# A windowed-attention layer: two score triangles in one square, and four banks for the first group's projections

## Chip, cores and metric

The kernel runs on all 8 cores of one Trainium2 chip. The time is that of the slowest core, in device microseconds, for one execution of the whole program. The kernel before took 549.8 us, the median of three runs (548.71 to 569.85).

## The reference, cut

Two post-norm transformer layers on x of 4 x 512 x 512, in float32.

```python
x = layernorm(x + L0_attn(x))   # 32 query heads in 8 groups, head dim 128, RoPE, window of 128
x = layernorm(x + L0_ffn(x))    # silu-gated, 512 wide
x = layernorm(x + L1_attn(x))   # 32 heads of 16, ALiBi, causal
x = layernorm(x + L1_ffn(x))
...
allowed = (j <= i) & (j > i - SLIDING_WINDOW)          # L0_attn
scores = jnp.where(allowed, scores * sm_scale, neg)
attn = jax.nn.softmax(scores, axis=-1)
out = jnp.einsum('bhgqs,bshd->bqhgd', attn, v)
return out @ wo
```

A query sees its own position and the 127 before it. For a block of 128 queries these are a triangle in the block of keys of the same tokens (not later than the query) and a triangle in the block of keys just before (within the window). Together the two have exactly 128 allowed scores in each row.

## The kernel before, in words

Two cores share a batch element. In the first layer each computes all 512 tokens, as TT = 4 tiles of 128; in the second layer each has its own 256 of them as queries. Every float32 product is made of three matmuls of reduced precision (`three`, lines 484 to 486): both operands are split into a rounded high part and a low part that is the rest, and high x high, low x high and high x low are summed in PSUM. So every operand is made twice: a copy that rounds ("high") and a subtraction ("low"). GpSimd splits the weights so (lines 393, 395); SyncE's queue loads them.

Each engine has a program written out by hand, with semaphores between them; the order of the work is the order of the calls. The first layer's attention runs in steps n = 0 to 8. Step n interleaves the front of group n (a key, a value and four query projections, scores, softmax, transposes for four heads) with the back of group n - 1 (probabilities times values, `pv`; output projection, `wo_tile`). PSUM's eight banks are four pairs: A for projections, S for scores, T for transposes, O for outputs.

One head h of a group goes through these steps:

- A query projection fills a bank of A (`project`, 12 matmuls of 512 columns). ScalarE copies its halves crosswise to `work` (`swap`, line 1027, two copies of 64x512). VectorE makes `rotate` (lines 1347 to 1349, three operations of 512 columns). ScalarE rounds the result to the high part (q_hl, `high`), and VectorE subtracts it for the low part (q_hl at line 1326, `rot_low`, called q_l below).
- TensorE's `scores(h)`: per query block, 256 columns against the key block before and its own (block 0: only its own, 128). Two blocks share a bank of S.
- VectorE's `mask` (line 1372): per block one custom operation of 256 columns reads S, adds a table, writes to `probs` in SBUF and gives the row's maximum (negated) as `negmax`. That frees the bank.
- ScalarE's `exps` (line 1067) over `probs`, with row sums. Heads 0, 1 and 3 are scaled by VectorE (`normalise`: a reciprocal and four operations of line 1395), head 2 by ScalarE (`scale_probs`, line 1077).
- TensorE's `transposes(h)` (line 622): seven blocks of 128x128 (two of each query block, one of block 0) into both banks of T, four and three.
- ScalarE rounds these out of T (pT_hl, `pT_high`: 512 and 384 columns), VectorE subtracts (`pT_low`, line 1326, the same two pieces, one input in PSUM and one in SBUF).
- TensorE's `pv` into O, a copy and subtraction of that (aT_h, aT_l), then `wo_tile`, whose result VectorE adds to `xn` (`accumulate`, line 1428).

Value projections are copied to `work` and transposed back through T[0] (`v_transposes`, four blocks; `v_high`, `v_low`).

The banks in group 0: the key projection uses A[0], queries 0, 1 and 3 use A[1] and query 2 A[0], and the value A[0] (`Q_BANK`, line 516; `k_bank`, line 518). A query projection into A[1] therefore waits until VectorE has read the one before. Group 1's key goes to O[1].

Two points of a group are used as marks below. E is the start of the value transposes, right behind the fourth head's query projection on TensorE. s3 is the start of `scores(3)`, the fourth head's. Between them TensorE has `v_transposes`, `scores(2)`, `wo_tile(2)`, `transposes(1)` and `wo_tile(3)`; from s3 it goes on with `pv(0)`, `transposes(2)` and the next group.

Of the kernel before, what the change touches and what calls it, by code (L numbers as in the profile page):

```python
# [15 lines left out]
P = 128  # L16
# [35 lines left out]
def build(nc, x, xT, weights, b12, b12_rows, battn, bias_rows, rope, mask0, rel, ident, headscale, out):  # L52
# [3 lines left out]
    with ctx:  # L56
# [51 lines left out]
        probs = probs_all[:, :].rearrange("p (a i k) -> p a i k", i=4, k=256)  # L108
        cos_t, sin_t = tables[:, 0:SEQ], tables[:, SEQ:2 * SEQ]
        mask_t = tables[:, 2 * SEQ:3 * SEQ].rearrange("p (a k) -> p a k", a=2)  # L110
# [17 lines left out]
        A, S, T, O = bank[0:2], bank[2:4], bank[4:6], bank[6:8]  # L128
        SC = bank[2], bank[3], bank[0], bank[1]
# [28 lines left out]
        s_s_free = [sem(f"score_bank_free{i}") for i in range(2)]  # L158
        s_t = [sem(f"transpose_bank_full{i}") for i in range(2)]
        s_t_free = [sem(f"transpose_bank_free{i}") for i in range(2)]  # L160
# [10 lines left out]
        s_v = sem("v_ready")  # L171
        s_masked = sem("scores_masked")
        s_exp = sem("exp_done")
        s_recip = sem("third_head_reciprocals_ready")
        s_p = sem("probs_ready")
        s_pT_h = sem("pT_high_done")
# [98 lines left out]

        def slope(H):

            return float(SLOPES[H])
# [35 lines left out]
        def _(sp):  # L314
# [31 lines left out]
            sp.dma_start(mask_t, mask0).then_inc(s_mask, 16)  # L346
# [18 lines left out]
            sp.wait_ge(s_masked, 16 * GROUPS)  # L365
# [18 lines left out]
        def _(pool):  # L384
# [40 lines left out]
            for name, _, _ in LOADS[EARLY:LOAD_NO["query1"]]:  # L425
                if name[0] in "kqo" and name[-1] in "234567" and len(name) <= 3:

                    g = int(name[-1]) - 2
                    if name[0] == "k":
                        pool.wait_ge(s_a[0], 3 * g + 2)  # L430
                    elif name[0] == "q":
                        pool.wait_ge(s_a[1], 3 * g + 3)
                    else:
                        pool.wait_ge(s_o[1], 4 * g + 4)
                elif name in ("up0a", "up0b"):

                    pool.wait_ge(s_a[1], 3 * (LAST - (name == "up0a")) + 3)
                elif name == "down0":
                    pool.wait_ge(s_o[1], 4 * (LAST - 1) + 4)
                elif name == "key1":  # L440
                    pool.wait_ge(s_a[0], 3 * LAST + 2)
# [60 lines left out]
        def own_tokens(part, c):  # L502

            return part[:, c, :].rearrange("p (y a s) -> p y a s", y=2, a=4)[:, :, 0:4:3, :]
# [18 lines left out]
        T_BLOCKS = [[(0, 0), (1, 0), (1, 1), (2, 1)], [(2, 2), (3, 2), (3, 3)]]  # L523

        @block.tensor
        def _(pe):
# [42 lines left out]
            def l0_step(n):  # L569
# [8 lines left out]
                def k(n):  # L578
                    weight_half_ready(f"kv{n}", 0)
                    if n != 1:  # L580
                        after(pe, s_a_free[0], 3 * n)
                    project(k_bank(n)[:, :], f"kv{n}", P, 0, all_tokens, x_chunk if n == 0 else None).then_inc(s_a[0], 1)

                def v(n):
                    after(pe, s_a_free[0], 3 * n + (n != 1))
                    weight_half_ready(f"kv{n}", 1)
                    project(A[0][:, :], f"kv{n}", P, HC * P, all_tokens).then_inc(s_a[0], 1)

                def q(n, h):
# [4 lines left out]
                    b, use = Q_BANK[h]  # L594
                    after(pe, s_a_free[b], 3 * n + use)
# [17 lines left out]

                def transposes(n, h):
# [3 lines left out]
                    for b in range(2):  # L618
                        after(pe, s_t_free[b], (5 * n + h + (h > 0)) if b == 0 else (4 * n + h))
                        for k, (i, j) in enumerate(T_BLOCKS[b]):  # L620
                            c0 = (j - i + 1) * P
                            last = nc.tensor.transpose(T[b][:, k * P:(k + 1) * P],  # L622
                                                       probs[:, h % 2, i, c0:c0 + P], ident_t[:, :])
                        last.then_inc(s_t[b], 1)

                def v_transposes():
                    pe.wait_ge(s_vT, n + 1)
                    after(pe, s_t_free[0], 5 * n + 1)
                    for t in range(TT):
                        last = nc.tensor.transpose(T[0][:, t * P:(t + 1) * P], work[:, 4, t * P:(t + 1) * P],  # L630
                                                   ident_t[:, :])
                    last.then_inc(s_t[0], 1)

                def pv(n, h):
                    b, p = h % 2, n % 2
                    pe.wait_ge(s_pT, 4 * n + h + 1)
                    if h == 0:
                        pe.wait_ge(s_v, n + 1)
                    after(pe, s_o_free[b], 4 * n + h // 2)
# [29 lines left out]
                def wo_chunk(c):  # L669
                    if c == 0:  # L670
                        weights_ready(f"o{n1}")
                        for b in range(2):

                            pe.wait_ge(s_a_free[b], 3 * GROUPS)
                            pe.wait_ge(s_s_free[b], 4 * GROUPS)
# [4 lines left out]
                if front and n != 1:  # L680
                    k(n)
                if n == 1:

                    pe.wait_ge(s_a_free[0], 3 + 1)
                if back:
                    pv(n1, 1)
                if front and n != 1:
                    q(n, 0)
                if back:
                    if not front:  # L690
                        wo_chunk(0)
                        for t in HALF_TILES[1]:
                            wo_last(t, (0,))
                    transposes(n1, 3)
                    pv(n1, 2)
                if front and n > 1:
                    v(n)
                if front:
                    q(n, 1)
                if back:  # L700
                    if not front:
                        wo_chunk(1)
                    pv(n1, 3)
                if front:
                    scores(0)
                    if not back:
                        v(n)
                    q(n, 2)
# [1178 lines left out]
```

## Time and profile before

| | us | share of the span |
|---|---|---|
| median of three runs | 549.8 | |
| the profiled execution | 547.06 | |
| its span, slowest core (all: 539.8 to 545.1) | 545.1 | |
| TensorE busy | 506.1 | 93% |
| VectorE busy | 423.5 | 78% |
| GpSimd busy | 301.8 | 55% |
| ScalarE busy | 290.4 | 53% |
| chain that ended last: TensorE, VectorE, ScalarE | | 60%, 25%, 7% |

The span goes from the first to the last instruction that the profiler recorded on the slowest core; the execution's own time lies 2.0 around it. Mean granted TensorE clocks of the cores are 0.974 to 0.985 of full speed. A group of rows is named by line, engine and operation; "DVE" is VectorE, "ACT" ScalarE, "POOL" GpSimd, "PE" TensorE. In a timeline each row has the start in us from the start of the span and then the duration. TensorE's matmuls are pipelined, so that the distance between starts says more than a duration.

### The profile page before, as it was taken

How to read it: one execution, taken by the hardware profiler on the slowest of the kernel's cores; microseconds unless marked ns; L12 is line 12 of the kernel's file. 1: busy time of each engine (PE TensorE's matmuls, PEld its weight loads, DVE VectorE, ACT ScalarE, POOL GpSimd, SP SyncE). 2: the span in 40 equal slices, each digit the busy share in tenths (PEclk: the TensorE clock that was granted, in tenths of full speed). 3: DMA queues.
4: the chain of work that ended last, by engine and by line, in shares of the span. 5: the costliest groups of instructions: out<-in, count | busy, mean ns of one | idle time of the engine just before them, and what ended most of it. 6: DMA issues, size and time to landing. Idle time of an engine off the chain costs nothing.

```text
span 545.1 us, 9858 instructions; the slowest of 8 cores (539.8 to 545.1 us)
## 1 busy us (share of the span) xinstructions
PE 506.1 (93%) x3336; PEld 433.3 (79%) x3336; DVE 423.5 (78%) x1057; ACT 290.4 (53%) x751; POOL 301.8 (55%) x490
## 2 busy tenths in 40 slices
PE   3787799999999999999999999997999998999793
PEld 2566688888888888888888888886998986777672
DVE  2555689888888888888887888878879559888585
ACT  3455853755756655656565555550212348887410
POOL 0679798992961970971860770696955849211010
PEclk9798799999999999999999999998999999999998
DMA  7255422321221221212130130133041323000001
GB/s 154 96 173 155 114 78 82 112 78 40 90 71 35 78 65 53 77 40 78 43 114 2 38 115 3 39 104 110 2 132 42 104 72 109 9 3 1 2 2 38
DMA packets 13010, 37.55 MB, mean 69 GB/s; under 512 B 1824, under 2 KB 1952, under 8 KB 12832
## 3 DMA queue, kind: packets, MB, share of 16 engines
q1 hardware_dynamic: 12960, 36.91, 22.6%
q8 instruction: 27, 0.44, 0.4%
q14 instruction: 23, 0.19, 0.1%
HBM read 36.38 MB, written 0.52 MB: 68 GB/s over the span
## 4 chain that ended last, share of the span: by engine, by line
PE 60%; DVE 25%; ACT 7%; issue 5%; DMA 2%; DVEq 0%; SPq 0%; ACTq 0%
PE bank L484 15%; PE bank L485 15%; PE bank L486 15%; PE bank L841 4%; DVE probs L1372 4%; PE bank L827 3%; PE bank L622 3%; DVE probs L1395 3%; DVE work L1349 2%; DVE work L1347 2%; ACT work L1027 2%; DMA stage<-in_w_q 2%; DVE work L1348 2%; PE bank L867 2%; ACT probs L1067 2%
## 5 line engine op out<-in xcount | busy, mean ns | idle before, releaser
L393 POOL CAST wq_h<-stage 128x256 fp32r<-128x256 f32 x92 | 44.2, 480 | 103.9 <-PE bank L486 92.6
L484 PE MATMUL bank<-xT_h,wq_h 128*128 128x512 f32 (+1 forms) x200 | 73.7, 368 | 9.8 <-DVE work L1347 5.1
L395 POOL TENSOR_TENSOR wo_l<-stage,wo_h 128x256 fp32r<-128x256 f32 x96 | 76.1, 792 | 7.7
L1027 ACT ACTIVATE work<-bank 64x512 f32<-64x512 f32 (+3 forms) x105 | 60.8, 580 | 33.0 <-PE bank L486 23.9
L395 POOL TENSOR_TENSOR wq_l<-stage,wq_h 128x256 fp32r<-128x256 f32 x92 | 73.7, 801 | 7.4
L485 PE MATMUL bank<-xT_l,wq_h 128*128 128x512 f32 (+1 forms) x200 | 72.7, 363 | 0.0
L486 PE MATMUL bank<-xT_h,wq_l 128*128 128x512 f32 (+1 forms) x200 | 72.3, 362 | 0.0
L1067 ACT ACTIVATE probs<-probs,negmax 128x256 f32<-128x256 f32 (+1 forms) x128 | 60.4, 477 | 10.9 <-DVE negmax L1372 9.9
L484 PE MATMUL bank<-wo_h,aT_h 128*128 128x512 f32 x152 | 61.4, 404 | 0.8 <-DVE aT_l L1326 0.8
L486 PE MATMUL bank<-wo_h,aT_l 128*128 128x512 f32 x152 | 59.5, 391 | 0.0
L485 PE MATMUL bank<-wo_l,aT_h 128*128 128x512 f32 x152 | 59.3, 390 | 0.0
L1027 ACT ACTIVATE q_hl<-work 128x512 fp32r<-128x512 f32 x32 | 20.2, 633 | 70.2 <-DVE work L1349 70.2
L1372 DVE CUSTOM_DVE_ANT_0 probs<-bank,tables 128x256 f32<-128x256 f32 (+1 forms) x128 | 44.7, 386 | 14.7 <-DVE negmax L1372 7.2
L484 PEld LDWEIGHTS bank<-xT_h,wq_h 128*128 128x128 f32 x200 | 39.3, 197 | 16.2 <-issue 8.4
L393 POOL CAST wo_h<-stage 128x256 fp32r<-128x256 f32 x96 | 43.8, 457 | 7.4 <-PE bank L486 6.9
L486 PEld LDWEIGHTS bank<-xT_h,wq_l 128*128 128x128 f32 x200 | 39.5, 197 | 5.8
L484 PE MATMUL bank<-xT_h,wkv_h 128*128 128x512 f32 (+1 forms) x96 | 36.1, 376 | 7.7 <-DVE xT_l L1326 7.7
L485 PEld LDWEIGHTS bank<-xT_l,wq_h 128*128 128x128 f32 x200 | 39.4, 197 | 4.8
L395 POOL TENSOR_TENSOR wkv_l<-stage,wkv_h 128x256 fp32r<-128x256 f32 x46 | 39.1, 850 | 3.7
L484 PE MATMUL bank<-pT_hl,v_hl 128*128 128x256 f32 (+1 forms) x128 | 36.5, 285 | 3.4 <-DVE work L1347 3.4
L1347 DVE TENSOR_TENSOR work<-bank,tables 128x512 f32<-128x512 f32 x40 | 27.6, 691 | 14.4 <-ACT work L1027 12.2
L1326 DVE TENSOR_TENSOR pT_hl<-bank,pT_hl 128x512 fp32r<-128x512 f32 x64 | 36.6, 612 | 1.3
(160 smaller groups left out, 1419.8 us busy)
## 6 DMA issues: line engine op xcount, KB each, us to landing
stage<-in_w_o SPq DMA_DIRECT2D x16, 512.0 KB, 3.6
stage<-in_w_q SPq DMA_DIRECT2D x14, 512.0 KB, 4.0
stage<-in_w_kv SPq DMA_DIRECT2D x16, 256.0 KB, 2.8
stage<-in_w_down SPq DMA_DIRECT2D x4, 512.0 KB, 3.5
probs<-in_xT SPq DMA_DIRECT2D x4, 256.0 KB, 5.7
stage<-in_w_q SPq DMA_DIRECT2D x4, 256.0 KB, 9.0
xn<-in_x SPq DMA_DIRECT2D x1, 1024.0 KB, 7.8
stage<-in_w_up0a SPq DMA_DIRECT2D x2, 512.0 KB, 3.8
```

The source lines that it names most:

```text
L393: nc.gpsimd.tensor_copy(w_h[key][:, piece], raw).then_inc(s_high, 1)
L395: last = nc.gpsimd.tensor_tensor(w_l[key][:, piece], raw, word(w_h[key][:, piece]), ALU.subtract)
L484: nc.tensor.matmul(out_ap, ah, bh, start=first, stop=False, skip_group_check=skip)
L485: nc.tensor.matmul(out_ap, ah, bl, start=False, stop=False, skip_group_check=skip)
L486: return nc.tensor.matmul(out_ap, al, bh, start=False, stop=last, skip_group_check=skip)
L622: last = nc.tensor.transpose(T[b][:, k * P:(k + 1) * P], probs[:, h % 2, i, c0:c0 + P], ident_t[:, :])
L841: last = nc.tensor.transpose(T[u % 2][:, j * P:(j + 1) * P], probs_ring[u % RING][:, j * P:(j + 1) * P], ident_t[:, :])
L1027: return nc.scalar.activation(dst, src, ACT.Copy)
L1067: nc.scalar.activation(probs[:, h % 2, i, lo:256], probs[:, h % 2, i, lo:256], ACT.Exp, bias=negmax[:, col:col + 1], scale=-1.0, accum_out ...
L1326: return nc.vector.tensor_tensor(dst, src, word(high), ALU.subtract)
L1347: nc.vector.tensor_tensor(rot, src[:, :], cos_t, ALU.mult).then_inc(s_a_free[b], 1)
L1372: nc.vector.tensor_tensor_reduce(out=probs[:, h % 2, i, lo:256], in0=S[i // 2][:, (i % 2) * 256 + lo:(i % 2) * 256 + 256], in1=mask_t[:, i ...
```

## The change

*Triangles.* The tokens are ordered so that all tiles have one local order, and one table of which key is later than the query serves every block. `merge(h)` takes the place of `mask`: within the bank of S, a predicated copy writes the older block's triangle over the disallowed part of the block's own square, for two query blocks at once, and a maximum over 128 columns gives `negmax`. Block 0's older square is set to a large negative number once. `exps` read 128 columns of each block out of PSUM, and they free the bank. `scale_probs` on ScalarE serves all heads; VectorE makes only the reciprocals (`invert_sums`). `transposes` are four per head, into one bank of T. `pT_mask` on VectorE then takes the two triangles apart again: two masked copies, of 512 and 384 columns, from PSUM to a buffer in SBUF (`pT_raw`, in `ring`). `pT_high` (ScalarE, 896 columns) and `pT_low` (VectorE, 896 columns) both read that buffer. The scale of the scores is folded into the rope tables.

*Banks of group 0.* Its key goes to O[1] and its value to O[0]; its queries take A[1], A[0], A[1], A[0].

*Order.* The calls of every engine are written out anew. TensorE: `v(0)` moves behind the last query projection of group 0, and `transposes(0)` behind `wo_tile(1)`.

```diff
-        Q_BANK = ((1, 0), (1, 1), (0, 2), (1, 2))
+        def q_at(n, h):
+            if n == 0:
+                return ((1, 0), (0, 0), (1, 1), (0, 1))[h]
+            return ((1, 0), (1, 1), (0, 2 - (n == 1)), (1, 2))[h]
         def k_bank(n):
-            return O[1] if n == 1 else A[0]
+            return O[1] if n < 2 else A[0]
...
+                        nc.vector.copy_predicated(S_pair[b][:, :, 1, :],
+                                                  older_t.bitcast(i32).unsqueeze(1).to_broadcast([P, 2, P]),
+                                                  S_pair[b][:, :, 0, :]).then_inc(s_merged, 1)
...
+                        nc.vector.tensor_reduce(negmax[:, col:col + 2], S_pair[b][:, :, 1, :], mybir.AxisListType.X, ALU.max,
+                                                negate=True).then_inc(s_masked, 1)
...
-                            after(pe, s_s_free[i // 2], 4 * n + h)
+                            after(pe, s_exp, 4 * (4 * n + h - 1) + i + 2)
...
+                    nc.vector.tensor_tensor(raw[:, :, 0, :], blocks, same_T.unsqueeze(1).to_broadcast([P, TT, P]), ALU.mult)
+                    nc.vector.tensor_tensor(raw[:, 0:TT - 1, 1, :], blocks[:, 1:, :],
+                                            older_T.unsqueeze(1).to_broadcast([P, TT - 1, P]), ALU.mult).then_inc(s_pT_raw, 1)
...
+                    low(pT_l[:, h % 2, :].rearrange("p (j k) -> p j k", k=P),
+                        pT_raw[:, h % 2].rearrange("p j d k -> p (j d) k")[:, 0:7, :],
+                        pT_h[:, h % 2, :].rearrange("p (j k) -> p j k", k=P)).then_inc(s_pT, 1)
```

VectorE's queue in a middle group, from head 0's transposed probabilities to the fourth head's low part, before:

```order
L1326 TENSOR_TENSOR pT_hl<-bank,pT_hl 128x512
L1326 TENSOR_TENSOR pT_hl<-bank,pT_hl 128x384
L1428 TENSOR_TENSOR xn<-bank,xn 128x512
L1391 RECIPROCAL recips<-sums 128x4
L1395 TENSOR_SCALAR probs<-probs,recips 128x128
L1395 TENSOR_SCALAR probs<-probs,recips 128x256 x3
L1428 TENSOR_TENSOR xn<-bank,xn 128x512
L1326 TENSOR_TENSOR v_hl<-bank,v_hl 128x512
L1347 TENSOR_TENSOR work<-bank,tables 128x512
L1348 TENSOR_TENSOR work<-work,tables 128x512
L1349 TENSOR_TENSOR work<-work 128x512
```

Half of the third head's `mask` follows there, and then the fourth head's q_hl. The same stretch of VectorE's queue in the changed kernel, from the subtraction of head 0 (L1388, pT_hl) to the fourth head's q_hl:

```order
L1388 TENSOR_TENSOR pT_hl<-ring,pT_hl 128x896
L1448 RECIPROCAL recips<-sums 128x4
L1485 TENSOR_TENSOR xn<-bank,xn 128x512
L1436 COPY_PREDICATED bank<-tables,bank 128x2x128 x2
L1442 TENSOR_REDUCE negmax<-bank 128x2 x2
L1388 TENSOR_TENSOR v_hl<-bank,v_hl 128x512
L1413 TENSOR_TENSOR work<-bank,tables 128x512
L1415 TENSOR_TENSOR work<-work,tables 128x512
L1416 TENSOR_TENSOR work<-work 128x512
L1448 RECIPROCAL recips<-sums 128x4
L1388 TENSOR_TENSOR q_hl<-work,q_hl 128x512
```

The four scalings (L1395) are gone from VectorE, one `accumulate` (xn) has moved out of the stretch, all of the third head's `merge` (L1436, L1442) now stands ahead of v_hl and the rotation, and pT_hl reads `ring` in SBUF. On ScalarE the same stretch, from the second head's exponentials, was:

```order
L1027 ACTIVATE pT_hl<-bank 128x512
L1027 ACTIVATE pT_hl<-bank 128x384
L1067 ACTIVATE probs,sums<-probs,negmax 128x128
L1067 ACTIVATE probs,sums<-probs,negmax 128x256 x3
L1027 ACTIVATE work<-bank 64x512 x2
L1027 ACTIVATE v_hl<-bank 128x512
L1027 ACTIVATE q_hl<-work 128x512
```

In the changed kernel it is:

```order
L1116 ACTIVATE probs,sums<-bank,negmax 128x128 x4
L1070 ACTIVATE work<-bank 64x512 x2
L1070 ACTIVATE pT_hl<-ring 128x896
L1070 ACTIVATE v_hl<-bank 128x512
L1126 ACTIVATE probs<-probs,recips 128x128 x4
L1116 ACTIVATE probs,sums<-bank,negmax 128x128 x4
L1070 ACTIVATE q_hl<-work 128x512
```

The rounding of head 0's transposed probabilities (pT_hl) has moved behind the second head's exponentials and the fourth head's swap (64x512), and the second head's scaling and the third head's exponentials now stand ahead of the fourth head's q_hl.

## Rows read from the trace of the kernel before

**Rows 1.** Page, busy tenths in 40 equal slices of the span: TensorE, VectorE.

```profile
PE   3787799999999999999999999997999998999793
...
DVE  2555689888888888888887888878879559888585
```

**Rows 2.** Timeline of PE, fourth head's first score matmul: start us, us.

```profile
97.60 0.33 PE L484 MATMUL bank<-k_hl,q_hl 128*128 128x128 f32 x1
...
268.31 0.22 PE L484 MATMUL bank<-k_hl,q_hl 128*128 128x128 f32 x1
...
353.28 0.22 PE L484 MATMUL bank<-k_hl,q_hl 128*128 128x128 f32 x1
```

**Rows 3.** Timeline of PE, transposes of one group and what follows them.

```profile
260.18 0.60 PE L630 MATMUL bank<-ident_t,work 128*128 128x128 f32 x4
260.54 0.31 PE L484 MATMUL bank<-k_hl,q_hl 128*128 128x128 f32 x1
...
264.78 0.92 PE L622 MATMUL bank<-ident_t,probs 128*128 128x128 f32 x7
265.46 0.47 PE L484 MATMUL bank<-wo_h,aT_h 128*128 128x512 f32 x1
```

**Rows 4.** Timeline of ACT after the fourth head's query projection.

```profile
260.38 1.20 ACT L1027 ACTIVATE work<-bank 64x512 f32<-64x512 f32 x2 [1.52 <-PE bank L486]
...
266.19 0.63 ACT L1027 ACTIVATE q_hl<-work 128x512 fp32r<-128x512 f32 x1 [3.99 <-DVE work L1349]
```

**Rows 5.** Timeline of DVE, same stretch, up to the fourth head's q_l.

```profile
262.83 0.67 DVE L1326 TENSOR_TENSOR v_hl<-bank,v_hl 128x512 fp32r<-128x512 f32 x1
263.65 0.69 DVE L1347 TENSOR_TENSOR work<-bank,tables 128x512 f32<-128x512 f32 x1
...
265.06 1.10 DVE L1349 TENSOR_TENSOR work<-work 128x512 f32<-128x512 f32 x1
...
266.46 0.29 DVE L1372 CUSTOM_DVE_ANT_0 probs<-bank,tables 128x128 f32<-128x128 f32 x1 [0.30 <-DVE work L1349]
...
266.68 0.42 DVE L1372 CUSTOM_DVE_ANT_0 probs<-bank,tables 128x256 f32<-128x256 f32 x1
...
267.25 0.88 DVE L1326 TENSOR_TENSOR q_hl<-work,q_hl 128x512 fp32r<-128x512 f32 x1
```

**Rows 6.** Groups of DVE by line: xcount, busy us, mean ns, idle before.

```profile
L1372 DVE CUSTOM_DVE_ANT_0 probs<-bank,tables 128x256 f32<-128x256 f32 (+1 forms) x128 | 44.7, 386 | 14.7 <-DVE negmax L1372 7.2 <-DVE work L1349 4.8 <-PE bank L486 2.4
L1326 DVE TENSOR_TENSOR pT_hl<-bank,pT_hl 128x512 fp32r<-128x512 f32 x64 | 36.6, 612 | 1.3
...
L1395 DVE TENSOR_SCALAR probs<-probs,recips 128x128 f32<-128x128 f32 (+1 forms) x84 | 34.3, 470 | 0.7
...
L1348 DVE TENSOR_TENSOR work<-work,tables 128x512 f32<-128x512 f32 x40 | 31.5, 788 | 0.0
```

**Rows 7.** Groups of ACT by line, the copy of 512 columns from SBUF.

```profile
L1027 ACT ACTIVATE q_hl<-work 128x512 fp32r<-128x512 f32 x32 | 20.2, 633 | 70.2 <-DVE work L1349 70.2
```

**Rows 8.** Timeline of PE, first two groups: rows with [idle before <-releaser], then group 1's scores.

```profile
21.54 0.62 PE L484 MATMUL bank<-xT_h,wq_h 128*128 128x512 f32 x1 [2.10 <-DVE work L1347]
...
32.62 0.47 PE L484 MATMUL bank<-xT_h,wq_h 128*128 128x512 f32 x1 [2.35 <-ACTq L1060]
...
48.11 0.47 PE L484 MATMUL bank<-xT_h,wq_h 128*128 128x512 f32 x1 [2.95 <-DVE work L1347]
...
63.24 0.58 PE L484 MATMUL bank<-pT_hl,v_hl 128*128 128x256 f32 x1 [3.43 <-DVE work L1347]
...
73.83 0.27 PE L484 MATMUL bank<-k_hl,q_hl 128*128 128x128 f32 x1
```

**Rows 9.** Windows of PE: length, busy us (x), granted clock, DMA share, GB/s.

```profile
20.00:26.00 6.00, 4.46 (x13) 0.72 0.14 44
...
60.00:70.00 10.00, 6.76 (x33) 0.66 0.50 108
```

**Rows 10.** Timeline of PE, second head's probabilities times values, last group.

```profile
356.88 0.36 PE L484 MATMUL bank<-pT_hl,v_hl 128*128 128x256 f32 x1
```

More of the change, by code:

```diff
@@ L685, in l0_step @@
-                if back:
-                    pv(n1, 1)
-                if front and n != 1:
-                    q(n, 0)
[L689 to L697, printed above, removed]
+                if not back:
+                    k(0)
+                    q(0, 0)
+                    q(0, 1)
+                    scores(0)
+                    q(0, 2)
+                    scores(1)
+                    q(0, 3)
+                    v(0)
+                    transposes(0, 0)
+                    k(1)
+                    v_transposes()
+                    scores(2)
+                    q(1, 0)
+                    transposes(0, 1)
+                    scores(3)
+                    pv(0, 0)
+                    v(1)
+                    transposes(0, 2)
+                    return
@@ L698, in l0_step @@
+                if front and n > 1:
+                    k(n)
+                pv(n1, 1)
+                if front and n > 1:
+                    q(n, 0)
+                if not front:
+                    wo_chunk(0)
+                    for t in HALF_TILES[1]:
+                        wo_last(t, (0,))
+                transposes(n1, 3)
+                pv(n1, 2)
                 if front:
+                    if n > 1:
+                        v(n)
                     q(n, 1)
[L700 to L708, printed above, removed]
-                if back and not front:
+                else:
+                    wo_chunk(1)
+                pv(n1, 3)
+                if not front:
                     wo_chunk(2)
@@ L1045, in swap @@
                     src = k_bank(n) if item == 0 else A[b]
-                    act.wait_ge(s_a[b], 3 * n + use + 1)
+                    if item == 0 and n < 2:
+                        act.wait_ge(s_kv0, 1 + 2 * n)
+                    else:
+                        act.wait_ge(s_a[b], full)
                     after(act, s_swap_free[sbuf], sidx)
@@ new lines, in l0_step @@
+                    v_copy()
+                    swap(n, 2)
+                aT_high(n1, 3)
+                if not front:
+                    return
+                high(n, 2)
+                exps(0)
+                swap(n, 3)
+                scale_probs(n, 0)
+                high(n, 3)
+                exps(1)
+                swap(n, 4)
+                pT_high(n, 0)
+                v_high()
+                scale_probs(n, 1)
+                exps(2)
+                high(n, 4)
+                scale_probs(n, 2)
@@ L1805, in position_tables @@
     cos, sin = np.cos(ang).astype(np.float32), np.sin(ang).astype(np.float32)
-    masks = []
-    for parity in range(2):
-        q = local[parity][:, None]
-        before = np.where(local[1 - parity][None, :] > q, 0.0, -BIG)
-        same = np.where(local[parity][None, :] <= q, 0.0, -BIG)
-        masks.append(np.concatenate([before, same], 1))
+    scale = np.float32(np.sqrt(L0_SCALE))
+    older = (local[None, :] > local[:, None]).astype(np.float32)
     rel = []
```

476 lines of the change are left out of this document (243 added, 233 removed).

## The prediction

> **What bounds the kernel now.** I read the busy slices first: TensorE stands at 9 tenths in nearly every slice from the sixth to the twenty-seventh, VectorE at 8 [rows 1]. TensorE is the bound of the first layer's middle, and VectorE is close behind it. Then I looked for a point that comes back in every group: s3, the first score matmul of the fourth head. It starts at 97.60 in group 1 and at 353.28 in group 7 [rows 2], six periods in 255.68 us, 42.61 each. A second point is E, where the value transposes start, right behind the fourth head's query projection. E is 260.18 and the next s3 268.31 [rows 2, 3], so E to s3 takes 8.13 and s3 to the next E 34.48.
>
> The third view is what ScalarE and VectorE do between E and s3, since s3 needs that projection rotated and split. ScalarE's two swap copies start at 260.38 and take 1.20 [rows 4]; VectorE rotates from 263.65 to 266.16, ScalarE rounds until 266.82, and VectorE's low part ends at 268.13 [rows 4, 5]. That is 0.18 before s3: TensorE does not wait, but this chain has no slack. The forecast rests on that. The last view is TensorE's waits in the first two groups: 2.10, 2.35, 2.95 and 3.43, together 10.83 [rows 8].
>
> **The change part by part.**
>
> *Transposes.* Seven take 265.46 - 264.78 = 0.68, four take 260.54 - 260.18 = 0.36 [rows 3]: 0.32 less a head, 1.28 a group, 10.2 in 32 heads. Three of a group's four lie between s3 and E, one between E and s3. With TensorE alone, s3 to E would be 34.48 - 0.96 = 33.5 and E to s3 8.13 - 0.32 = 7.8.
>
> *VectorE, masks.* Per head four masks of 0.386 [rows 6] give way to two predicated copies and two maxima of 256 columns. No row shows either. Nearest rows: the mask of 256 columns (0.42), that of 128 columns (0.22 to the next instruction) and a 512-column operation (0.69) [rows 5]. That bounds a head at 0.9 to 2.8; I take 1.55, four times 0.35 and an end, since width and memory are those of the 256-column mask. The read of the accumulator goes too.
>
> *VectorE, scaling and split.* The four scalings of heads 0, 1 and 3 (34.3 us in 21 heads, 1.63 a head) go to ScalarE. The two low parts of a head's transposes (36.6 / 32 = 1.14 a head [rows 6]) become two masked copies of the same sizes from PSUM, so 1.14 again, and a new subtraction over 896 columns with both inputs in SBUF. For 512 columns such operations took 0.788 in the mean [rows 6], 0.88 and 1.10 while GpSimd split weights [rows 5], against 0.69 and less from PSUM. Per column that makes 1.2 (from 0.69) to 1.9 (from 1.10), and 1.1 if part of it is fixed. I take 1.35, near the mean's 1.38.
>
> The Trainium skill's page "SBUF — State Buffer", section "Who interferes with whom", says that a VectorE instruction with two SBUF inputs contends with a GpSimd one that reads SBUF, and one with a single SBUF input does not. The rows agree in direction. By it this subtraction is the wrong form where GpSimd splits weights, which it does right after E; without contention it would be 1.1 and the period below 0.25 shorter.
>
> So VectorE's load in a group hardly moves: - 4.9 (three scalings) + 5.4 (four subtractions) - 0.2 or so for the masks. ScalarE gains some 3 us a group, for scaling three more heads less the narrower exponentials, and hides it in its idle time (3.99 us at one place [rows 4]). What matters is the order.
>
> *The order after E.* On ScalarE the rounding of head 0's transposed probabilities now stands behind the exponentials of head 1 and the swap of the fourth head. On VectorE the low part of these probabilities stands ahead of everything that leads to s3, and waits for that rounding; it has finished all before it and sits idle until then, where before it scaled head 1's probabilities. From E:
> - swap 0.20 + 1.20 [rows 4];
> - rounding 896 columns on ScalarE 0.95 (512 took 0.633 [rows 7]; by width 1.11, so 0.63 to 1.11);
> - low part 1.35 (1.1 to 1.9);
> - reciprocal and one accumulation 0.9 (the latter as v_low's 0.67 [rows 5]);
> - copies and maxima of head 2 1.55 (0.9 to 2.8);
> - v_low 0.75 with its gap;
> - rotation 2.5 [rows 5], rounding 0.65 [rows 4], low part 0.9 [rows 5].
>
> Sum 10.95, call it 11.0, against TensorE's 7.8: it waits 3.2 before s3. Part of that shows already at head 1's transposes, whose scaling waits for the reciprocal in this chain.
>
> *After s3.* VectorE: accumulate 0.7, masked copies 1.14, accumulate 0.7, copies and maxima 1.55, masked copies 1.14, low part 1.35 = 6.6 until the second head's product with the values may start. TensorE gets there after scores 1.4, product 1.4, transposes 0.36 and a key projection 2.75 = 5.9 (estimates from the spacing of such rows). It waits 0.7.
>
> *Period.* 33.5 + 0.7 + 11.0 = 45.2 against 42.61: +2.6, and six of them +15.6. With all low ends it is 33.5 + 8.9, or - 0.2 a period; with all high ends 33.5 + 1.3 + 13.9, or +6.1. All ends at once are unlikely.
>
> *First group.* Key and value now use the two output banks, queries two banks by turns, so the second query projection follows the first at once. But scores of head 0 need its swap (1.2), rotation (2.5), rounding (0.65), and key and query low parts (0.9 each): 6.1 after the first projection's end, with one projection of 2.75 to cover it. I followed the three queues in the new order with the durations above: TensorE waits about 2.9 before the first scores, 1.1 before the second, 1.0 and 1.4 around head 2's transposes, 3.4 before head 3's (its scaling now stands behind another rounding and a swap) and 1.5 before the next projection: 11.3, no less than 10.83. What is gained is four heads' transposes at 0.32, so 1.3, and projections at full speed: the granted clock was 0.72 around the first and 0.66 around the last of the old waits [rows 9], some 5.7 us lost, of which I keep 4.2. Scores of group 1 then start 5.5 before their 73.83 [rows 8]; 3 to 8. From there to s3 takes 33.5 - 19.3 + 11.0 = 25.3 against 97.60 - 73.83 = 23.8: +1.5.
>
> *Last group.* No key projection covers the second head's product. It started 356.88 - 353.28 = 3.60 after s3 [rows 2, 10], and will 6.7 after: +3.1, less one set of transposes 0.32: +2.8 (1 to 4). The second layer takes the same instructions.
>
> *Sum.* - 5.5 + 1.5 + 15.6 + 2.8 = +14.4. The profiled execution took 547.06 (its span 545.1 and 2.0 around it) and would take 561.5. The median of the runs, 549.8, lies 2.7 above it; the same +14.4 gives 564.2.
>
> **The rivals.**
>
> *The transposes come through.* TensorE sets the pace as before, so 32 x 0.32 = 10.2 go, and 5.5 at the start less the 1.3 counted twice: - 14.4, 535. For it: the 9 tenths. Against it: the 0.18 of slack. The Trainium skill's page "Perfetto Trace Analysis", section "Identifying the Most-Contended Engine", says to optimise the engine with the highest occupancy first; by that rule this rival would be the case.
>
> *The new operations are cheap.* Predicated copies and maxima take 0.22 each like the narrow mask, the SBUF subtraction 1.1, the rounding 0.8: the chain is 9.2, the period 33.5 + 0.3 + 9.2 = 43.0, +0.4. Then - 5.5 + 0.5 + 2.4 + 2 = - 0.6: about 549, not slower. It decides at a chain of some 9.5. For it: these operations have no row. Against it: swap, rotation, rounding and low part alone are 5.5 of rows that do not change.
>
> *The clock drops at every new wait.* After the waits of 2.10 and 3.43 matmuls ran at about half speed [rows 8, 9]; the new wait before s3 is of that size. Some 3.4 us at half speed cost 1.7, of which 0.7 hide in the wait after it: +1.0 a group, +6 to +10 in all, 572. Against it: the wait of 2.35 shows no such rows. The Trainium skill's page "TensorE: Matmul & The Clock Gate", section "What's actually happening", says that the throttled clock is the default and activity releases it; by that rule this rival gains.
>
> **How the numbers follow.** Forecast 0.50 (its own range 556 to 574, for the chain between 9.9 and 12.3), cheap operations 0.30, clock 0.13, transposes 0.07. About 2% or 11 us is what a measurement of this kernel tells from no change, so slower begins at 561. Over 2% slower: the clock's 0.13, 0.36 of the forecast and 0.04 of the cheap case, 0.53. Faster: 0.07. Within 2%: 0.40. For 8 in 10 I leave out half of the fastest rival and a third of the cheap case below 546, and the worst of the clock above 580.
>
> **What would show it.** Right: s3 every 45 us; ahead of it an idle TensorE that ends with VectorE's q_l; VectorE's 896-column low part waiting for ScalarE; four transposes in 0.36. Wrong in a size: predicated copies well off 0.35, or that subtraction off 1.35. The step from E to s3 is wrong if s3 comes every 42.6 or less, or if TensorE's idle time is ended by something other than this chain.

## The result, and the profile after

The changed kernel took 551.42 us, the median of 20 runs, against 548.55 us before (20 runs). The ratio is 1.0055 with a 95% interval of 1.0036 to 1.0074: slower by 3.0 us, where the prediction had 14.4 and a range from 546 to 580 around 564.2. The sign was right, the size five times too large. The rival of cheap operations, "about 549, not slower", came nearer. In some runs the cores of one die or both show a lower granted clock and the time is some per cent longer; the ratios leave such runs out.

The profiled execution's span grew from 545.1 to 548.8, on another core (3, before 4). The page's busy slices of TensorE and VectorE answer to [rows 1]: TensorE has more eights among its nines, so it waits in the middle now.

```profile
PE   3699798998999899899899899877999998999893
...
DVE  3668877987886986985987796767869559888685
```

The timeline of PE has s3 of groups 1, 5 and 7 (91.38, 268.11, 354.91), E of group 5 (258.16), that group's `transposes(1)` (263.3) and the last group's second product (361.07); they answer to [rows 2, 3, 10].

```profile
91.38 0.33 PE L520 MATMUL bank<-k_hl,q_hl 128*128 128x128 f32 x1 [1.75 <-DVE q_hl L1388]
...
258.16 0.38 PE L677 MATMUL bank<-ident_t,work 128*128 128x128 f32 x2
...
263.30 0.65 PE L669 MATMUL bank<-ident_t,probs 128*128 128x128 f32 x4 [0.39 <-ACT probs L1126]
...
268.11 0.33 PE L520 MATMUL bank<-k_hl,q_hl 128*128 128x128 f32 x1 [1.41 <-DVE q_hl L1388]
...
354.91 0.33 PE L520 MATMUL bank<-k_hl,q_hl 128*128 128x128 f32 x1 [1.41 <-DVE q_hl L1388]
...
361.07 0.39 PE L520 MATMUL bank<-pT_hl,v_hl 128*128 128x256 f32 x1 [2.66 <-DVE pT_hl L1388]
```

Four things are to be seen. Each s3 ends an idle TensorE, by VectorE's q_l (q_hl L1388): the forecast wait is there. From group 5 to group 7 the period is (354.91 - 268.11) / 2 = 43.40, where 45.2 was forecast. E to s3 is 268.11 - 258.16 = 9.95, forecast 11.0. And the second product of the last group starts 6.16 after s3, forecast 6.7.

The two engines between E and s3, ScalarE and then VectorE, in rows that answer to [rows 4, 5]:

```profile
258.35 1.20 ACT L1070 ACTIVATE work<-bank 64x512 f32<-64x512 f32 x2 [3.04 <-PE bank L522]
259.57 0.95 ACT L1070 ACTIVATE pT_hl<-ring 128x896 fp32r<-128x896 f32 x1
...
266.62 0.63 ACT L1070 ACTIVATE q_hl<-work 128x512 fp32r<-128x512 f32 x1 [1.58 <-DVE work L1416]
```

```profile
260.56 1.28 DVE L1388 TENSOR_TENSOR pT_hl<-ring,pT_hl 128x896 fp32r<-128x896 f32 x1 [3.11 <-ACT pT_hl L1070]
261.76 0.17 DVE L1448 RECIPROCAL recips<-sums 128x4 f32<-128x4 f32 x1
261.85 0.65 DVE L1485 TENSOR_TENSOR xn<-bank,xn 128x512 f32<-128x512 f32 x1
262.43 0.74 DVE L1436 COPY_PREDICATED bank<-tables,bank 128x256 f32<-128x256 int32 x2
263.09 0.74 DVE L1442 TENSOR_REDUCE negmax<-bank 128x2 f32<-128x256 f32 x2
263.75 0.67 DVE L1388 TENSOR_TENSOR v_hl<-bank,v_hl 128x512 fp32r<-128x512 f32 x1
264.35 0.67 DVE L1413 TENSOR_TENSOR work<-bank,tables 128x512 f32<-128x512 f32 x1
264.95 0.83 DVE L1415 TENSOR_TENSOR work<-work,tables 128x512 f32<-128x512 f32 x1
265.81 0.77 DVE L1416 TENSOR_TENSOR work<-work 128x512 f32<-128x512 f32 x1
...
267.28 0.78 DVE L1388 TENSOR_TENSOR q_hl<-work,q_hl 128x512 fp32r<-128x512 f32 x1 [0.37 <-ACT q_hl L1070]
```

This is the order that the prediction wrote down, and each step starts where the one before it ends or just ahead of that end: swap at 258.35, rounding at 259.57, subtraction at 260.56, and so on to q_l at 267.28. In VectorE's groups by line, the rows that replace those of [rows 6] give the operations that had no row:

```profile
L1388 DVE TENSOR_TENSOR pT_hl<-ring,pT_hl 128x896 fp32r<-128x896 f32 x32 | 40.8, 1275 | 24.6 <-ACT pT_hl L1070 22.6 <-DVE work L1416 0.2
...
L1436 DVE COPY_PREDICATED bank<-tables,bank 128x256 f32<-128x256 int32 x64 | 24.4, 421 | 10.0 <-PE bank L522 6.1 <-DVE work L1416 3.9
L1442 DVE TENSOR_REDUCE negmax<-bank 128x2 f32<-128x256 f32 x64 | 23.8, 412 | 0.0
```

A predicated copy of 256 columns took 0.421 in the mean, a maximum of as many 0.412, the subtraction over 896 columns 1.275 (forecast 1.35). These are listed durations. From start to start the two copies and two maxima above took 1.32 together (262.43 to 263.75), 0.33 each, where the forecast had 0.35 each and an end.

The waits of the first group (TensorE's timeline; they answer to [rows 8]) are fewer, not gone:

```profile
19.36 0.50 PE L520 MATMUL bank<-xT_h,wq_h 128*128 128x512 f32 x1 [2.04 <-DVE wq_l L1388]
...
25.07 0.48 PE L520 MATMUL bank<-k_hl,q_hl 128*128 128x128 f32 x1 [2.67 <-DVE q_hl L1388]
...
59.06 1.11 PE L669 MATMUL bank<-ident_t,probs 128*128 128x128 f32 x4 [3.06 <-ACT probs L1126]
```

For where the time went, the slowest core is not enough, as cores differ by some us. The medians over the eight cores of each profiled execution, from the same timelines:

| us | before | after | difference | forecast |
|---|---|---|---|---|
| start to s3 of group 1 | 95.73 | 91.75 | - 3.98 | - 4.0 (- 5.5 + 1.5) |
| six periods | 255.85 | 260.53 | + 4.68 | + 15.6 |
| s3 of group 7 to the end | 190.47 | 193.29 | + 2.82 | + 2.8 |

One term of the sum failed, the period. On the slowest core the six periods grew by more, 7.85. Its first two took 44.98 each, and the four after them 43.38 to 43.40. In windows of PE behind s3 of groups 1, 2, 3 and 5 on that core (us, busy us, granted clock, DMA share, GB/s) the clock was below full speed in the first two alone:

```profile
91.38:95.00 3.62, 3.62 (x23) 0.70 0.41 114
136.36:140.00 3.64, 3.64 (x20) 0.62 0.19 71
181.34:185.00 3.66, 3.65 (x30) 1.00 0.21 66
268.11:272.00 3.89, 3.89 (x31) 1.00 0.26 64
```

So the rival of the clock was there too, in two groups of this core and one each of two others: three times 1.6 us and once 1.0.

### The profile page after: what moved, and what is told of

Same layout as the page of the kernel before. It is cut to its first block, busy times and chain, and to the rows that moved or that the text cites. A ratio compares the mean times of both kernels' runs of the same rounds, so it can differ in the third digit from the quotient of the medians.

```text
span 548.8 us, 9503 instructions; the slowest of 8 cores (544.5 to 548.8 us)
## 1 busy us (share of the span) xinstructions
PE 498.6 (91%) x3240; PEld 421.3 (77%) x3240; DVE 420.9 (77%) x878; ACT 297.3 (54%) x803; POOL 329.5 (60%) x490
## 4 chain that ended last, share of the span: by engine, by line
PE 71%; DVE 17%; ACT 7%; issue 4%; DMA 1%; DVEq 0%; SPq 0%; ACTq 0%
PE bank L520 20%; PE bank L521 19%; PE bank L522 19%; PE bank L884 4%; PE bank L870 3%; ACT work L1070 2%; PE bank L669 2%; PE bank L910 2%; ACT pT_hl L1070 2%; DVE work L1416 1%; DVE work L1415 1%; DMA probs<-in_xT 1%; DVE q_hl L1388 1%; DVE bank L1436 1%; DVE work L1413 1%
## 5 line engine op out<-in xcount | busy, mean ns | idle before, releaser
L426 POOL CAST wq_h<-stage 128x256 fp32r<-128x256 f32 x92 | 51.1, 556 | 85.3 <-PE bank L522 74.6
L428 POOL TENSOR_TENSOR wo_l<-stage,wo_h 128x256 fp32r<-128x256 f32 x96 | 79.0, 823 | 7.7
L428 POOL TENSOR_TENSOR wq_l<-stage,wq_h 128x256 fp32r<-128x256 f32 x92 | 76.8, 835 | 7.4
L521 PE MATMUL bank<-xT_l,wq_h 128*128 128x512 f32 (+1 forms) x200 | 71.0, 355 | 0.0
L1388 DVE TENSOR_TENSOR pT_hl<-ring,pT_hl 128x896 fp32r<-128x896 f32 x32 | 40.8, 1275 | 24.6 <-ACT pT_hl L1070 22.6
L426 POOL CAST wo_h<-stage 128x256 fp32r<-128x256 f32 x96 | 55.4, 577 | 6.9 <-PE bank L522 6.9
L1116 ACT ACTIVATE probs<-bank,negmax 128x128 f32<-128x128 f32 x128 | 45.2, 366 | 19.0 <-DVE negmax L1442 19.0
L520 PE MATMUL bank<-k_hl,q_hl 128*128 128x256 f32 (+1 forms) x128 | 38.6, 301 | 13.2 <-DVE q_hl L1388 13.2
L1070 ACT ACTIVATE pT_hl<-ring 128x896 fp32r<-128x896 f32 x32 | 30.6, 957 | 28.5 <-DVE ring L1457 28.3
L1126 ACT ACTIVATE probs<-probs,recips 128x128 f32<-128x128 f32 x128 | 40.9, 390 | 8.5 <-DVE recips L1448 8.2
```

Source lines behind the costliest of these rows:

```text
L426: nc.gpsimd.tensor_copy(w_h[key][:, piece], raw).then_inc(s_high, 1)
L428: last = nc.gpsimd.tensor_tensor(w_l[key][:, piece], raw, word(w_h[key][:, piece]), ALU.subtract)
L520: nc.tensor.matmul(out_ap, ah, bh, start=first, stop=False, skip_group_check=skip)
L521: nc.tensor.matmul(out_ap, ah, bl, start=False, stop=False, skip_group_check=skip)
L1070: return nc.scalar.activation(dst, src, ACT.Copy)
L1116: nc.scalar.activation(probs[:, h % 2, i, :], S_pair[i // 2][:, i % 2, 1, :], ACT.Exp, bias=negmax[:, col:col + 1], scale=1.0, accum_out=s ...
```

## The experiments

Each is the changed kernel with one edit, but e6, which builds on e1. Ratios are to the kernel before, and 1.0055 is that of the changed kernel. Three theories are told apart: that the chain from E over ScalarE and VectorE to s3 sets the period ("chain"), that VectorE's load as such does ("load"), and that the waits cost through the clock after them ("clock").

**e1, the rounding ahead of the swap.**

```diff
                 exps(1)
+                pT_high(n, 0)
                 swap(n, 4)
-                pT_high(n, 0)
                 v_high()
```

> The changed kernel with one call moved on ScalarE: the rounding of head 0's transposed probabilities ahead of the fourth head's swap, into the 3.0 us in which ScalarE waits for that projection. Nothing is added or left out. Chain theory (the way from E over ScalarE and VectorE to s3 sets the period): the rounding's 0.95 and the subtraction's 1.2 leave the chain, TensorE gets to s3 in about 7.9 after E and finds it ready; the period falls from 43.39 to 41.2 to 41.7, the two groups at 45.0 on the slowest core lose their spells at a lower clock too, and the time falls from 551.4 to 536 to 541. Load theory (VectorE's work as such sets the pace, wherever it stands): no change, 550 to 553, period 43.4. Clock theory (the waits cost mainly by the lower clock after them): 3 us back, 547 to 549, period 43.0.

Measured: 535.83, ratio 0.976 (0.9688 to 0.9833). Two neighbouring s3 in its timeline of PE:

```profile
253.03 0.33 PE L520 MATMUL bank<-k_hl,q_hl 128*128 128x128 f32 x1
...
294.20 0.33 PE L520 MATMUL bank<-k_hl,q_hl 128*128 128x128 f32 x1
```

The period is 41.17 and no wait is left: E to s3 takes 7.93, the rest 33.24. Head 0's subtraction now starts 0.28 ahead of E (253.03 - 7.93 = 245.10) where it started 2.40 behind it, and is shorter, 1.09. The second row, for later, is the last operation of the fourth head's rotation:

```profile
244.82 1.09 DVE L1388 TENSOR_TENSOR pT_hl<-ring,pT_hl 128x896 fp32r<-128x896 f32 x1 [0.42 <-ACT pT_hl L1070]
...
250.24 1.11 DVE L1416 TENSOR_TENSOR work<-work 128x512 f32<-128x512 f32 x1
```

One call moved on one engine turns 3 us lost into 13 us gained. The chain theory stands, the load theory falls: no engine has a different load here.

**e2 and e3, copies and maxima twice, in the chain and outside it.** The diff is that of e2; e3 has `h == 0`.

```diff
+                        if n > 0 and h == 2:
+                            link(nc.vector.copy_predicated(...))
                         nc.vector.copy_predicated(...).then_inc(s_merged, 1)
...
+                        if n > 0 and h == 2:
+                            link(nc.vector.tensor_reduce(...))
                         nc.vector.tensor_reduce(...).then_inc(s_masked, 1)
```

> The changed kernel with the third head's two predicated copies and two maxima done twice in groups 1 to 7 (the same result); they stand in the chain from E to s3. Chain theory: each group gets longer by what they take, 1.3 to 1.7 us, s3 comes every 44.7 to 45.1, and the time grows by 9 to 12, to 560 to 564. Load theory: VectorE has 10 us of idle time a group, so up to 2 us are lost, 551 to 554. Clock theory: as the chain, and 2 to 5 us more through longer waits.

> The same doubling for the first head of groups 1 to 7, which stands after s3 and ahead of E. Chain theory: VectorE has slack there (the second head's q_l ends 1.5 us ahead of its scores, and ScalarE's copy for the third head's rotation is waited for by 1.0), so at most 0.3 a group, 551 to 554, period 43.4 to 43.7. Load theory: the same as the doubling for the third head, whatever that gives.

Measured: e2 580.48, ratio 1.0556 (1.0502 to 1.0609); e3 ratio 1.0106 (1.0024 to 1.0187). The same work costs 27 us in the chain and some 3 outside it. In e3 TensorE waits a little in a new place, for an output's low part ahead of `wo_tile(0)`; the period is 43.75 to 44.16, up to 0.5 above what was expected:

```profile
163.85 0.50 PE L520 MATMUL bank<-wo_h,aT_h 128*128 128x512 f32 x1 [0.35 <-DVE aT_l L1388]
```

In e2 the chain theory had the mechanism and half the size. E to s3 grew by 2.15 (the doubled operations wait for each other), but the period by 4.4:

```profile
237.87 0.47 PE L520 MATMUL bank<-k_hl,q_hl 128*128 128x128 f32 x1 [3.55 <-DVE q_hl L1388]
...
285.65 0.47 PE L520 MATMUL bank<-k_hl,q_hl 128*128 128x128 f32 x1 [3.54 <-DVE q_hl L1388]
```

The windows behind an s3 of e2 (190.10) show the other half. TensorE waited 3.54, then ran at the lower of its two clock levels (0.50, 1.2 GHz) for 3.5 us and came back within the next 4.4:

```profile
190.10:193.60 3.50, 3.50 (x16) 0.50 0.47 150
193.60:198.00 4.40, 4.40 (x24) 0.78 0.20 60
198.00:202.00 4.00, 4.00 (x25) 1.00 0.05 10
```

**e4, seven transposes again.**

```diff
-                    for i in range(TT):
+                    for i in (1, 2, 3, 0, 1, 2, 3):
                         last = nc.tensor.transpose(T[b][:, i * P:(i + 1) * P], probs[:, h % 2, i, :], ident_t[:, :])
```

> The changed kernel with seven transposes a head again, three of them done twice (the same result), which takes the TensorE saving away and leaves all else. Chain theory: of a group's four heads three lie between s3 and E, where TensorE sets the pace: 3 times 0.25 to 0.32, so 0.75 to 0.95 a group and 5 to 7 in all, 556 to 559; the fourth is hidden in the wait before s3. If TensorE's saving were hidden throughout: 551 to 552. If it came through in full: 8 to 10 more, 560.

Measured: ratio 1.0124 (1.0035 to 1.0213), period 44.2. That is 0.8 more a group, most of the 1.0 by which three heads' transposes got longer (0.33 each from start to start); E to s3 stays at 9.95, and the wait there shrinks from 1.41 to 1.08. So the saving comes through for the three heads outside the chain, less 0.2, and not for the fourth, as the prediction had it.

**e5, group 0's queries in their old banks.**

```diff
-                return ((1, 0), (0, 0), (1, 1), (0, 1))[h]
+                return ((1, 0), (1, 1), (0, 0), (1, 2))[h]
...
-            return 3 * n - 1 if b else max(2, 3 * n - 2)
+            return 3 * n if b else max(1, 3 * n - 3)
```

> The changed kernel with group 0's queries in the banks they had before (0, 1 and 3 in one bank, 2 in the other); key and value stay in the output banks, and the order stays. If rotating and splitting bound the start, as the prediction's first-group part has it (no fewer us of waits with four banks): the second query projection starts up to 2 us later into time that was waited anyway, s3 of group 1 moves by 0 to 1.5 and the time by 0 to 1.5, to 551 to 553. If the banks are what brought the start forward: s3 of group 1 moves back by 4 to 6, and the time is 555 to 558.

Measured: ratio 1.0102 (1.0063 to 1.0142), which overlaps that of the changed kernel. On the median core s3 of group 1 stands at 91.65, with the new banks at 91.75. The query banks bring the start nothing that can be told. The median span is 546.3, and 546.1 with the new banks.

**e7, only the maxima twice.** The same edit as e2 with the maxima alone.

> The changed kernel with only the third head's two maxima done twice in groups 1 to 7 (the same result): half the dose of the doubling that lengthened the chain by 2.15 and the period by 4.4. By the chain alone: 0.8 to 1.1 a group, period 44.2 to 44.5, time 557 to 559. If a wait of some 2.3 before s3 already lowers the granted clock after it in every group, as waits of 3.54 did and waits of 1.41 did not: 1.7 to 2.3 more a group, period 46 to 46.8, time 568 to 574. In between: some groups or some cores only, 559 to 567.

Measured: 565.06, ratio 1.0337 (1.0288 to 1.0386), the "in between". E to s3 is 11.1 and the wait before s3 2.56. Over eight cores and six periods, 26 of 48 took 44.2 to 44.8 and 22 took 45.7 or more. The slowest core has both, behind the waits that end at 231.45 and at 275.99:

```profile
231.45:235.00 3.55, 3.55 (x29) 1.00 0.44 143
275.99:279.50 3.51, 3.51 (x23) 0.74 0.46 141
279.50:283.50 4.00, 4.00 (x19) 0.80 0.32 93
```

**e8, the subtraction later on VectorE.**

```diff
                 rot_low(n, 3)
-                pT_low(n, 0)
                 invert_sums(n, 1)
...
                 rot_low(n, 4)
+                pT_low(n, 0)
                 accumulate(2)
```

> The changed kernel with ScalarE's order kept and VectorE's subtraction of head 0 moved behind the fourth head's q_l instead; its first product with the values comes after s3 anyway. Chain theory: it is the subtraction's place on VectorE that counts, not the swap's on ScalarE (the swap copies start 0.19 after E in the changed kernel): E to s3 falls from 9.95 to 7.9 to 8.2, the product with the values waits 0 to 0.5 more, period 41.2 to 42, time 536 to 542, like the first version. If the rounding's place on ScalarE is what counts: period 43 or more, 549 to 552.

Measured: 543.21, ratio 0.9926 (0.9899 to 0.9952). E to s3 is 7.94, so it is the subtraction's place on VectorE that counts. The period is 42.57 and the time 543.21, both above what was expected, since the subtraction is late for other work now. TensorE's timeline has the first head's product, which waits 0.55 for an accumulation, and the second head's, which waits 0.35 for its own subtraction. Against e1 the two products start 0.72 and a further 0.68 later in the group, which is all of the 1.40 between the periods:

```profile
260.67 0.36 PE L520 MATMUL bank<-pT_hl,v_hl 128*128 128x256 f32 x1 [0.55 <-DVE xn L1485]
...
265.81 0.39 PE L520 MATMUL bank<-pT_hl,v_hl 128*128 128x256 f32 x1 [0.35 <-DVE pT_hl L1388]
```

**e9, GpSimd's query weights later.**

```diff
                         pool.wait_ge(s_a[q_at(g, 3)[0]], q_done(g, 3))
+                        pool.wait_ge(s_s[1], 4 * g + 4)
```

> The changed kernel with GpSimd's splitting of the query weights held back until the fourth head's scores are done, in groups 0 to 5; in groups 6 and 7 GpSimd splits other weights right after E, as now. If the SBUF operations of the chain are longer for GpSimd's work beside them (the subtraction took 1.28 to 1.41 beside it and 1.09 without): E to s3 falls from 9.95 to 9.2 to 9.5 in groups 1 to 5 and stays at 9.95 in groups 6 and 7, the period to 42.6 to 43.0, the waits before s3 to 0.7 to 1.0; 545 to 549 in all. If the sizes of the chain do not come from GpSimd: E to s3 stays at 9.95 throughout, 550 to 553. If GpSimd is then late with the weights: TensorE waits for wq_l, and the time is above 553.

Measured: 547.82, ratio 0.9987 (0.9964 to 1.001). The waits before s3 in group 5, where the edit acts, and in group 7, where it doesn't:

```profile
264.44 0.33 PE L521 MATMUL bank<-k_hl,q_hl 128*128 128x128 f32 x1 [1.08 <-DVE q_hl L1389]
...
351.43 0.33 PE L521 MATMUL bank<-k_hl,q_hl 128*128 128x128 f32 x1 [1.41 <-DVE q_hl L1389]
```

E to s3 is 9.45 in groups 2 to 5 and 9.96 in groups 6 and 7 of the same execution: GpSimd's splitting beside the chain costs it 0.51. Part of it is paid elsewhere, as s3 to E grows from 33.44 to 33.64. Head 0's subtraction and the rotation's second operation, group 5 and then group 7:

```profile
257.39 1.09 DVE L1389 TENSOR_TENSOR pT_hl<-ring,pT_hl 128x896 fp32r<-128x896 f32 x1 [3.11 <-ACT pT_hl L1071]
...
261.59 0.68 DVE L1416 TENSOR_TENSOR work<-work,tables 128x512 f32<-128x512 f32 x1
...
343.87 1.28 DVE L1389 TENSOR_TENSOR pT_hl<-ring,pT_hl 128x896 fp32r<-128x896 f32 x1 [3.11 <-ACT pT_hl L1071]
...
348.26 0.84 DVE L1416 TENSOR_TENSOR work<-work,tables 128x512 f32<-128x512 f32 x1
```

The 0.51 falls on four operations of the chain alone, those with both inputs in SBUF: these two are shorter by 0.19 and 0.16, the rotation's last (0.77 to 0.69) by 0.08 and q_l (0.78 to 0.69) by 0.09. Every other VectorE operation of the chain takes the same to 0.01, the subtraction v_low with one input in PSUM among them (0.68 in both groups). This is the rule of the Trainium skill's page "SBUF — State Buffer", section "Who interferes with whom", weighed in the prediction: two SBUF inputs contend with GpSimd's reads, one does not. The period without the splitting beside it is 43.09, so 0.30 shorter, where the prediction had 0.25 for the subtraction alone.

**e10, the second head scaled by VectorE.** `scale_probs(n, 1)` goes from ScalarE, and VectorE's reciprocal of that head is followed by four operations.

```diff
+                        for i in range(TT):
+                            pr = probs[:, h % 2, i, :]
+                            last = nc.vector.tensor_scalar(pr, pr, recips[:, c0 + i:c0 + i + 1], None, ALU.mult)
```

> The changed kernel with the second head of groups 1 to 7 scaled by VectorE again (four operations of 128 columns behind the reciprocal, in the chain from E to s3) and not by ScalarE. Chain theory: the part of the change that moves the scaling to ScalarE is worth what these take, 0.8 to 1.1 a group and so 43.4 becomes 44.2 to 44.5, with spells at the lower clock in some groups as after waits of 2.56; 558 to 566. If ScalarE's scaling is itself on the way to s3 (it stands ahead of the third head's exponentials and q_l's rounding there): no change, 549 to 553.

Measured: 571.8, ratio 1.0421 (1.036 to 1.0482), above the range. E to s3 is 11.96, 2.0 longer, of which the scaling takes 1.6 (its row at 225.01, from the reciprocal's start at 224.81 to the accumulation's at 226.50, less the 0.09 that a reciprocal took to the next start in the changed kernel):

```profile
224.81 0.17 DVE L1448 RECIPROCAL recips<-sums 128x4 f32<-128x4 f32 x1
225.01 1.57 DVE L1451 TENSOR_SCALAR probs<-probs,recips 128x128 f32<-128x128 f32 x4
226.50 0.68 DVE L1492 TENSOR_TENSOR xn<-bank,xn 128x512 f32<-128x512 f32 x1
```

Seven groups times 2.0 are 14 of the 20 us; the rest goes with the clock, as TensorE waits 2.92 before s3 and 31 of 48 periods took over 46 where the others took 45.2 to 45.4. So without the move of this one head's scaling to ScalarE the change would have lost some 23 us and not 3. The other parts of the change were not taken back one by one in this way.

**e6, e1 with moves at the start and the end.**

```diff
                 scale_probs(n1, 3)
+                if n == 1:
+                    swap(1, 1)
...
                 accumulate(3)
+                if n == LAST:
+                    pT_low(n, 1)
                 merge(3)
```

Likewise group 0's last reciprocals go ahead of an output's low part, and the last group's first output copy ahead of the fourth head's exponentials.

> The version with the rounding ahead of the swap, with three more moves: group 0's last reciprocals ahead of an output's low part, and their scaling ahead of a swap (TensorE waited 3.06 for it); in the last group the second head's subtraction ahead of the fourth head's copies and maxima, and the first output's copy ahead of the fourth head's exponentials (TensorE waited 2.36 and 1.17). Chain theory: 1.3 at the start and 1.5 to 2.5 at the end, so 532 to 533.5 against 535.8. If other work takes their place at once: 535 to 536.5.

Measured: 534.31, ratio 0.9746 (0.9714 to 0.9777), which can't be told from e1. TensorE's waits at the end (2.36 and 1.17 in e1) became 0.84, 1.45 for an output's low part, and 0.73; at the start 3.06 became 1.71, and a wait for a weight of 1.20 came behind it. The new waits took most of it. Either version beats both kernels, by 2.4 to 2.5% against before.

## Why the prediction was wrong in size and right in place

*The step that failed* is "Sum 10.95, call it 11.0", with "It waits 0.7" beside it. Term by term, from one start to the next in the rows above:

| step from E | forecast | measured |
|---|---|---|
| swap | 1.40 | 1.41 |
| rounding of 896 columns | 0.95 | 0.99 |
| its low part | 1.35 | 1.20 |
| reciprocal and accumulation | 0.9 | 0.67 |
| copies and maxima | 1.55 | 1.32 |
| v_low | 0.75 | 0.60 |
| rotation | 2.5 | 2.27 |
| rounding | 0.65 | 0.66 |
| low part | 0.9 | 0.83 |
| sum | 10.95 | 9.95 |

ScalarE's terms hold. All six of VectorE's are too large, by 0.07 to 0.23, so the errors add up, to 1.06, and do not cancel. They have three causes. Some 0.46 comes from pricing by durations: on VectorE a listed duration runs on into the next operation. v_low is listed with 0.67 at 263.75, and the next operation starts at 264.35, after 0.60; the rows of the first four VectorE terms are listed 0.46 longer in sum than from start to start. The Trainium skill's page "Perfetto Trace Analysis", section "Optimizing Scalar/DVE Operations", says that the fixed overhead of an operation shows in a profile at about twice what it keeps the engine busy, since the write-acknowledgement half overlaps with the next instruction; these rows agree in direction. Where the next step is on another engine, the listed end counts: the rotation's last operation is listed to 266.58, and ScalarE starts at 266.62. Another 0.30 lies in the rotation and the last low part, where the overlap has no share: they were priced from 1.10 and 0.88 in [rows 5], and the same operations are listed with 0.77 and 0.78 here. Both have two SBUF inputs, and by e9 such operations depend on what GpSimd does beside them; e1 has 1.11 again at 250.24. The last 0.30 is 0.07 or 0.08 too much in the estimate of each of the first four terms, beyond the listed durations.

The wait of 0.7 behind s3 failed too: s3 to E took 33.44, against 33.5 + 0.7 in the forecast and 33.24 in e1, where TensorE does not wait. VectorE's 6.6 took 6.13 from s3 at 268.11, as the second head's subtraction is listed to 274.24; the second head's product starts at 274.29, some 0.1 after TensorE could have had it:

```profile
272.83 1.41 DVE L1388 TENSOR_TENSOR pT_hl<-ring,pT_hl 128x896 fp32r<-128x896 f32 x1
...
274.29 0.39 PE L520 MATMUL bank<-pT_hl,v_hl 128*128 128x256 f32 x1
```

Together 1.05 and 0.76 make the 1.8 by which the steady period missed its 45.2; six times that is 10.8, and the median core missed the term by 10.9.

Three sums of the prediction do not come out as written. The low and high ends beside the terms add up to 9.7 and 12.9, not 8.9 and 13.9. The two rows of [rows 9] give 5.1 us lost to the clock, not 5.7. And 33.5 - 19.3 + 11.0 is 25.2. Only the last is a term of the forecast, by 0.1. With the low end that the terms give, the measured 9.95 lies near the bottom of what they allowed.

*The other terms.* The total of the start was right, not its reasons. E of group 0 did not move on the median core (41.71 before, 41.81 after), so the projections at full speed gave nothing there. The gain came behind it: from this E to s3 of group 1 the medians of the cores fell from 53.9 to 49.7. Waits, which I had unchanged in sum, make about 1.2 of that (6.9 before, 5.7 after), five sets of transposes 1.6 at the forecast's 0.32, and the clock some 1.7 (the time multiplied by the share of the clock that was not granted, 5.1 before and 3.4 after); these are rough, as they add up to 4.5. By e5 the query banks have no measurable part in this. Which of the new calls has was not tried apart. The tail came out in total, in part by luck: the second head's product came 2.56 later and not 3.1, and a wait of 0.90 ahead of the fourth head's product (at 371.24, again for its subtraction), which I had not, made up for it.

*The rivals.* "The transposes come through" fails by e4: they do outside the chain, and within it they do not. "The new operations are cheap" had the sizes nearer, a chain of 9.2 against 9.95 (mine: 11.0), and the time within 3 us. "The clock drops at every new wait" holds for longer waits alone: never after 1.4, in 4 of 7 periods after 1.7 in the changed kernel, in 22 of 48 at some 2.56, and in 46 of 48 at some 3.54. At the chain that I forecast it would have held in part: e7 has a chain of 11.1 and took 565, which is my time, but the longer chain makes only 8 of its 15 us over the changed kernel.

## What to carry to other kernels

When a chain over two engines is what the bounding engine waits for, price each queued operation by the distance from its start to the next one's start, and not by its duration; six terms that all err a little to the same side, and a wait worked out from the like, were worth 11 us here. A handover to another engine goes by the listed end, and an operation with two SBUF inputs has no single price while GpSimd works beside it. Before a long order written by hand is judged, look for the operation that waits at the head of an engine's queue while that engine has ready work behind it, and for an idle stretch of the releasing engine just before: one call moved into ScalarE's 3 us was worth five times the change itself. And a wait of TensorE has two prices, its length and what the clock does behind it, so removing it can give back more than it takes.

## What had not been expected of the hardware

Two waits of the same length on the same core need not cost the same: behind waits of 2.56 the granted clock stayed at 1.00 in one group of e7 and was 0.74 and then 0.80 in the next. The clock's price for one period was 1.3 us there (45.9 against 44.6), 1.8 in e10 (47.0 against 45.2) and about 2.4 in e2 (47.8 against 45.3 and 45.5, its two undisturbed periods). A dose of 1.15 us in the chain so became 2.8% of the time, and a dose of 2.15 became 5.0%. VectorE's subtraction over 896 columns took 1.08 to 1.09 wherever GpSimd was idle beside it. With GpSimd at work beside it, it took 1.08 to 1.67 over all cores of the changed kernel, 1.28 and 1.41 at the two places shown above.
